# Digcn layers: three bias products folded into one that takes turned row sums

### What is the reference?

```python
u = einsum('bid,bjd->bij', h, h) / sqrt(D)
delta = softmax(u) * adjacency
attn = delta / (sum(delta, -1) + 1e-10)
hl = h @ wl.T + b_l
hs = h @ ws.T + b_s
hr = h @ wr.T + b_r
ctx = (attn * upper) @ hl + diag(attn)[..., None] * hs + (attn * lower) @ hr
out = relu(layernorm(ctx) * g + beta)
```

### What was edited?

The bias products leave the three projections. VectorE makes two row sums of delta in place of one: the diagonal's (`SD`) and the lower part's (`SR`), each with a pass over 128 columns that accumulates; ScalarE makes the upper part's as the difference from the whole sum (`PART`, `SL`), the diagonal's weight `DG`, and copies the three sums in fp32r into rows of a tile `sums` of zeros, twice; GpSimd writes their low part into a third place. One step later TensorE turns the tile by a product with an identity of 128 columns (`turn`), placed between right and self projection, ScalarE copies the result to `sumsT`, ahead of its pass `t`, and the context product ends with a single bias product of 128 rows: `sumsT` by `core.bias`, which holds the bias rows three times (high twice, low once). The bias is thus no longer in hl, hs and hr.

```diff
 NB = 13
+AGAIN_ROW = 13
 LO_ROW = 32
+BIAS_ROWS = LO_ROW + NB
 HEAD_STEPS = 4
...
                 pe.wait_ge(core.sem("consts"), 8 + len(SCALARS))
-                pe.wait_ge(core.sem("bias_ready"), 2)
+                pe.wait_ge(core.sem("bias_ready"), 4)
                 run(pe, [s.tensor for s in stages])
...
         self.gain = sb("gain", [128, BO + 1, D])
+        self.sums = sb("sums", [128, N], fp32r)
+        self.turn = sb("turn", [128, N], fp32r)
         even = [weight_tiles(self.arena, f"even{m}", N if m == 0 else 0) for m in range(3)]
...
     sp.wait_ge(core.sem("bias_clear"), 1)
-    for p in (0, LO_ROW):
+    for p in (0, AGAIN_ROW, LO_ROW):
         sp.dma_start(core.bias_raw[p:p + NB], core.bias_in).then_inc(core.sem("bias_loaded"), 16)
...
-    act.wait_ge(core.sem("bias_loaded"), 2 * 16)
+    act.wait_ge(core.sem("bias_loaded"), 3 * 16)
     act.activation(core.bias[:, :], core.bias_raw[:, :], ACT.Copy).then_inc(core.sem("bias_hi"), 1)
...
         .then_inc(core.sem("bias_ready"), 1)
+    dve.tensor_scalar(core.turn[:, :], core.ident[:, :], 1.0, None, ALU.mult).then_inc(core.sem("bias_ready"), 1)
+    dve.tensor_scalar(core.sums[:, :], core.ident[:, :], 0.0, None, ALU.mult).then_inc(core.sem("bias_ready"), 1)
     for m in range(WEIGHTS[0][1]):
...
-DigcnTiles = namedtuple("DigcnTiles", "xT32 hL hR selfp delta dscr eT eTs z t sm")
+DigcnTiles = namedtuple("DigcnTiles", "xT32 hL hR selfp delta dscr eT eTs z t sm sumsT")
...
     delta = sb("delta", [128, 2, N])
-    dscr = sb("dscr", [128, N])
+    dscr = sb("dscr", [128, 2, N])
     eT = sb("eT", [128, 2, N])
...
     t = sb("t", [128, 2, D])
-    sm = sb("sm", [128, 2, 32])
-    return DigcnTiles(xT32, hL, hR, selfp, delta, dscr, eT, eTs, z, t, sm)
+    sm = sb("sm", [128, 2, 36])
+    sumsT = sb("sumsT", [128, N], fp32r)
+    return DigcnTiles(xT32, hL, hR, selfp, delta, dscr, eT, eTs, z, t, sm, sumsT)
...
 def digcn(core, prev, n, tiles, x_src, res_src, dst, bias, gain, closing, banks):
...
     S, T, B = ph.sem, ph.upto, ph.moved
+    sums = core.sums
     temper = float(D) ** -0.5
...
     x, res, adj, y, o = core.x, core.res, core.adj, core.y, core.o
-    (xT32, hL, hR, selfp, delta, dscr, eT, eTs, z, t, sm) = tiles
+    (xT32, hL, hR, selfp, delta, dscr, eT, eTs, z, t, sm, sumsT) = tiles
     MX, NM, ES, DS, RS, RI, DG = range(7)
+    PART = 7
     ST, AG, VE, RSTD, NMR = 8, 14, 16, 17, 18
     ST2, AG2, VE2, RSTD2, NMR2 = 20, 26, 28, 29, 30
+    SL, SD, SR = 32, 33, 34
...
     def project(pe, bank, m, c):
-        core.bias_product(pe, bank[:, 0:D], bias + m)
         for kt in range(KT):
             last = mm3(pe, bank[:, 0:D], [v[:, kt] for v in xT(c)],
-                       [w[:, kt] for w in weights[m]], False, kt == KT - 1)
+                       [w[:, kt] for w in weights[m]], kt == 0, kt == KT - 1)
         return last
...
                        kt == 0, kt == KT - 1)
-            if kt == 0:
-                pe.matmul(left_of(c), core.pick[:, bias:bias + 1].to_broadcast([128, 128]), core.bias[:, :],
-                          start=False, stop=False)
         return last
...
             project(pe, bR, 2, c).then_inc(S("hR_ps"), 1)
+        if is_live(K, c - 1):
+            pe.wait_ge(S("sums_lo"), T("sums_lo", K, c - 1))
+            pe.wait_ge(S("sumsT"), T("sumsT", K, c - 2))
+            pe.wait_ge(S("z"), T("z", K, c - 2))
+            pe.matmul(bC[:, 3 * N:4 * N], sums[:, :], core.turn[:, :], start=True, stop=True)\
+                .then_inc(S("sums_ps"), 1)
         if is_live(K, c):
...
             pe.wait_ge(S("hR_lo"), T("hR_lo", K, c - 1))
-            pe.wait_ge(S("z"), T("z", K, c - 2))
+            pe.wait_ge(S("sumsT"), T("sumsT", K, c - 1))
             mm3(pe, bC[:, 0:D], [v[:, 0] for v in eTs], [v[:, (c - 1) % 2] for v in hL], True, False)
-            mm3(pe, bC[:, 0:D], [v[:, 1] for v in eTs], [v[:, (c - 1) % 2] for v in hR], False, True)\
+            mm3(pe, bC[:, 0:D], [v[:, 1] for v in eTs], [v[:, (c - 1) % 2] for v in hR], False, False)
+            pe.matmul(bC[:, 0:D], sumsT[:, :], core.bias[:, :], start=False, stop=True)\
                 .then_inc(S("ctx"), 1)
...
     def scalar_inner(act, K, c):
+        if is_live(K, c - 1):
+            act.wait_ge(S("sums_ps"), T("sums_ps", K, c - 1))
+            act.wait_ge(S("ctx"), T("ctx", K, c - 2))
+            act.activation(sumsT[:, :], bC[:, 3 * N:4 * N], ACT.Copy).then_inc(S("sumsT"), 1)
         if is_live(K, c - 2):
...
             act.activation(hR[0][:, c % 2], bR[:, 0:D], ACT.Copy).then_inc(S("hR_hi"), 1)
+        if is_live(K, c):
+            act.wait_ge(S("diag"), T("diag", K, c, per=2, extra=-1))
+            act.activation(col(c, DG), col(c, SD), ACT.Copy, scale=col(c, RI)).then_inc(S("row_sums"), 1)
...
             act.wait_ge(S("self_ps"), T("self_ps", K, c))
-            act.wait_ge(S("diag"), T("diag", K, c))
+            act.wait_ge(S("row_sums"), T("row_sums", K, c, per=3, extra=-2))
             act.wait_ge(S("z"), T("z", K, c - 2))
             act.activation(selfp[:, c % 2], bH[:, 0:D], ACT.Copy, scale=col(c, DG)).then_inc(S("self"), 1)
+
+    def scalar_sums(act, K, c):
+
+        if is_live(K, c):
+            act.activation(col(c, PART), col(c, SD), ACT.Identity, bias=col(c, DS), scale=-1.0).then_inc(S("row_sums"), 1)
+            act.wait_ge(S("row_sums"), T("row_sums", K, c, per=3, extra=-1))
+            act.wait_ge(S("diag"), T("diag", K, c, per=2))
+            act.activation(col(c, SL), col(c, SR), ACT.Identity, bias=col(c, PART), scale=-1.0).then_inc(S("row_sums"), 1)
+            act.wait_ge(S("row_sums"), T("row_sums", K, c, per=3))
+            act.wait_ge(S("sums_ps"), T("sums_ps", K, c - 1))
+            if isinstance(K, int) and K == 0 and c == 0:
+                if prev:
+                    act.activation(sums[:, 0:BIAS_ROWS], core.ident[:, 0:BIAS_ROWS], ACT.Copy, scale=0.0)\
+                        .then_inc(core.sem("bias_ready"), 1)
+                act.wait_ge(core.sem("bias_ready"), 4 if n == 0 else n + 1)
+            for row in (bias, LO_ROW + bias):
+                act.activation(sums[:, row:row + 3], col(c, SL, 3), ACT.Copy).then_inc(S("sums_hi"), 1)
...
         if is_live(K, c - 1):
+            pool.wait_ge(S("sums_hi"), T("sums_hi", K, c - 1, per=2))
+            pool.tensor_tensor(sums[:, AGAIN_ROW + bias:AGAIN_ROW + bias + 3], col(c - 1, SL, 3),
+                               sums[:, bias:bias + 3].bitcast(fp32), ALU.subtract).then_inc(S("sums_lo"), 1)
             pool.wait_ge(S("eT_hi"), T("eT_hi", K, c - 1))
...
             dve.wait_ge(S("eT_lo"), T("eT_lo", K, c - 2))
-            dve.tensor_tensor(eT[:, 0], bE[:, 0:N], core.lower[:, :], ALU.mult).then_inc(S("eT_u"), 1)
+            dve.tensor_tensor(eT[:, 0], bE[:, 0:N], core.lower[:, :], ALU.mult)
             dve.tensor_tensor(eT[:, 1], bE[:, 0:N], core.upper[:, :], ALU.mult).then_inc(S("eT"), 1)
...
             dve.wait_ge(S("rinv"), T("rinv", K, c))
-            dve.tensor_tensor_reduce(out=dscr[:, :], in0=delta[:, c % 2], in1=core.ident[:, :],
-                                     scale=col(c, RI), scalar=0.0, op0=ALU.mult, op1=ALU.add,
-                                     accum_out=col(c, DG)).then_inc(S("diag"), 1)
+            dve.scalar_tensor_tensor(dscr[:, 0], delta[:, c % 2], 1.0, core.ident[:, :], op0=ALU.mult,
+                                     op1=ALU.mult, accum_out=col(c, SD)).then_inc(S("diag"), 1)
+            dve.scalar_tensor_tensor(dscr[:, 1], delta[:, c % 2], 1.0, core.lower[:, :], op0=ALU.mult,
+                                     op1=ALU.mult, accum_out=col(c, SR)).then_inc(S("diag"), 1)
...
         sync, (turned, projections, context),
-        (scalar_head, scalar_scores, scalar_inner, scalar_right, scalar_outer, scalar_self),
+        (scalar_head, scalar_scores, scalar_inner, scalar_right, scalar_outer, scalar_self, scalar_sums),
         (gpsimd_head, gpsimd_weights, gpsimd_inner, gpsimd_turned, gpsimd_outer, gpsimd_gain),
```

More of the change, by code:

```diff
@@ L93, in program @@
         late = (bank[0], bank[3], bank[1], bank[2], bank[5], bank[6])
-        d4 = digcn(core, e3, 4, last, scratch[3], None, scratch[4], bias=7, gain=0, closing=False, banks=late)
-        d5 = digcn(core, d4, 5, last, scratch[4], scratch[3], out, bias=10, gain=2, closing=True, banks=late)
+        d4 = digcn(core, e3, 4, last, scratch[3], None, scratch[4], bias=7, gain=0,
+                    closing=False, banks=late)
+        d5 = digcn(core, d4, 5, last, scratch[4], scratch[3], out, bias=10, gain=2,
+                    closing=True, banks=late)
         stages = [s.programs for s in (d0, a1, e2, e3, d4, d5)]
```

### What did one profiled run look like?

One profiled execution on the slowest core, in us unless ns is written; L12 is line 12 of the kernel. 1 busy time (PEld: TensorE's weight loads), 2 busy tenths in 40 slices (PEclk: granted clock), 3 DMA queues, 4 the chain that ended last, 5 costly groups with the idle time before them and its releaser, 6 DMA issues. The chain is left out here.

```text
span 2859.6 us, 74581 instructions
## 1 busy us (share of the span) xinstructions
PE 2803.2 (98%) x20096; PEld 2671.0 (93%) x20096; DVE 2306.5 (81%) x8607; ACT 1668.8 (58%) x4603; POOL 2093.5 (73%) x3054
## 2 busy tenths in 40 slices
PE   7999998999999999999999999999999999999997
PEld 7999997999999998999999999998999999999997
DVE  6888886899999996777777888887777777888887
ACT  4655555888888885444444555554544445555554
POOL 5877775777676776777777888887766667777776
PEclk9999999999999999999999999999999999999998
DMA  6434343333333334333334444444222223333432
GB/s 157 95 93 95 93 96 71 98 81 73 79 73 79 73 77 105 77 82 79 81 78 128 109 107 109 110 105 100 66 66 67 66 64 81 94 95 94 95 94 70
DMA packets 821654, 254.22 MB, mean 89 GB/s; under 512 B 670090, under 2 KB 819364, under 8 KB 821412
## 3 DMA queue, kind: packets, MB, share of 16 engines
q1 hardware_dynamic: 821540, 252.87, 37.2%
HBM read 177.18 MB, written 79.69 MB: 90 GB/s over the span
## 5 line engine op out<-in xcount | busy, mean ns | idle before, releaser
L419 PE MATMUL bank<-even_hi 128*128 128x384 f32 (+1 forms) x1152 | 421.2, 366 | 17.3 <-POOL even_lo L654 16.1
L420 PE MATMUL bank<-even_lo,even_hi 128*128 128x384 f32 (+1 forms) x1152 | 411.2, 357 | 0.0
L421 PE MATMUL bank<-even_hi,even_lo 128*128 128x384 f32 (+1 forms) x1152 | 411.0, 357 | 0.0
L1434 POOL TENSOR_TENSOR e_attn<-e_attn,hs_attn 128x384 f32<-128x384 f32 x256 | 204.0, 828 | 134.0 <-DVE hs_attn L1463 134.0
L1372 ACT ACTIVATE e_attn<-a_attn,hs_attn 128x128 f32<-128x128 f32 x768 | 297.5, 395 | 0.6 <-DVE hs_attn L1474 0.6
L419 PEld LDWEIGHTS bank<-even_hi 128*128 128x128 f32 x1152 | 217.2, 189 | 40.9 <-issue 16.0
L421 PEld LDWEIGHTS bank<-even_hi,even_lo 128*128 128x128 f32 x1152 | 217.0, 188 | 16.8
L420 PEld LDWEIGHTS bank<-even_lo,even_hi 128*128 128x128 f32 x1152 | 217.4, 189 | 5.4
L419 PE MATMUL bank<-last_hi 128*128 128x384 f32 (+1 forms) x576 | 209.8, 364 | 0.0
L420 PE MATMUL bank<-last_lo,last_hi 128*128 128x384 f32 (+1 forms) x576 | 204.9, 356 | 0.0
L421 PE MATMUL bank<-last_hi,last_lo 128*128 128x384 f32 (+1 forms) x576 | 204.6, 355 | 0.0
(11 more groups left out here) (249 smaller groups left out, 10928.9 us busy)
## 6 DMA issues: line engine op xcount, KB each, us to landing
x<-scratch SPq DMA_DIRECT2D x1280, 48.0 KB, 2.3
scratch<-o SPq DMA_DIRECT2D x192, 192.0 KB, 2.3
res<-scratch SPq DMA_DIRECT2D x192, 192.0 KB, 2.4
adj<-adj SPq DMA_DIRECT2D x384, 64.0 KB, 2.0
scratch<-y SPq DMA_DIRECT2D x128, 192.0 KB, 1.9
x<-x SPq DMA_DIRECT2D x256, 48.0 KB, 2.3
res<-x SPq DMA_DIRECT2D x64, 192.0 KB, 2.4
out<-o SPq DMA_DIRECT2D x64, 192.0 KB, 1.9
```

Of the source, the lines that this page charges most:

```text
L419: pe.matmul(out, lhs[0], rhs[0], start=first, stop=False)
L420: pe.matmul(out, lhs[0], rhs[1], start=False, stop=False)
L421: return pe.matmul(out, lhs[1], rhs[0], start=False, stop=last)
L1434: pool.tensor_tensor(ee, ee, m[:, RK, part].unsqueeze(2).to_broadcast([128, KT, N]), ALU.mult)\
```

### What were the times without the change?

| | |
|---|---|
| median of 3 runs | 2864.91 us (2856.37 to 2865.85) |
| the profiled execution's own time | 2861.34 us |
| its span | 2859.6 us |
| TensorE busy over the span | 2803.2 us (98%) |
| VectorE, ScalarE, GpSimd busy | 81%, 58%, 73% |
| mean granted TensorE clock | 0.992 of full speed |

### Did it help?

Faster: a run takes 1.3% less time than it did.

| | before | after |
|---|---|---|
| median | 2864.51 us (2856.37 to 2865.85, 4 runs) | 2826.04 us (2819.57 to 2831.89, 4 runs) |
| ratio | | 0.9869, 95% interval 0.9854 to 0.9884 |
| the profiled execution | 2861.34 us | 2829.49 us |
| its span | 2859.6 us | 2827.7 us |

A forecast was written before the change was run, and what follows sets the result against it. TensorE's matmul slots were taken to bound the Digcn layers: 0.24 us a graph over 64 graphs and three layers gives 46 us, less a few us lost. Predicted 2822 us, range 2806 to 2848.

The forecast's parts named there:

- matmul slots of TensorE in the Digcn layers: Digcn layers: TensorE never stops, so the number of its slots sets the step; 0.24 us a graph saved, 46 us.
- The prices: TensorE's products: 0.175 us for each of 384 columns, 0.11 us for the one of 128; 25 us in all if that doubles.
- the term that was mis-sized: Time lost beside TensorE's shorter step in the Digcn layers: "a few us", with TensorE still setting the pace.
- busy all the time in the first layer: First Digcn layer: TensorE taken as busy for all 300.00 us of a stretch, as in the other two layers.
- VectorE at 6.1 us a step: Closing layers: VectorE busy 6.1 of 6.74 us a step, with some 0.3 us of added work.
- little slack would be left: Closing layers: with a step 0.24 us shorter, little of VectorE's 0.63 us a step of waiting remains.
- this wait: VectorE's wait for TensorE's transpose, 0.63 us a step before, the slack expected to take the added passes.
- The way to slower: Closing graphs: ScalarE's copy of the turned sums delays t and right half's copy; loop passes 6.98 us, 2878 us; slower 0.07.
- The step to be passed: Third Digcn layer before the change: 43 graphs in 300 us, a step of 6.98 us that a slower loop must exceed.
- ScalarE up to 5.4 us a step: ScalarE's busy time with six short passes added: from 4.0 to perhaps 5.4 us a step.

### Why was the prediction right, and where its sum was off?

**What set the result: matmul slots of TensorE in the Digcn layers.** The forecast said that TensorE runs there without a gap, so that a step is worth the sum of its matmuls. In the middle of the layers this was right, and it is the main cause of the gain: two products of 384 columns fewer a graph, and one of 128 more. With the three bias products left out and nothing in their place, the step fell from 6.946 to 6.407 us, 0.18 us a product, and the kernel took 2768 us. With the change it is 6.683 us, 0.263 us less (0.255 in the first layer), which would be 50.0 us over 3 x 64 graphs; the kernel went from 2864.5 to 2826.0 us, ratio 0.987.

**The prices.** The forecast took 0.175 us for a product of 384 columns and 0.11 for the one of 128, net 0.24 us a graph and 46 us in all. Measured were 0.18 us for each that went, 0.156 for the one that came (the changed kernel with that one left out has steps of 6.527 us in the second layer), and about 0.12 for the one that turns the sums: 0.125 by the ends of its neighbours, 0.120 by 0.539 - 0.156 - 0.263. So the gain in the middle of a layer was a tenth larger than forecast. The Trainium skill, page "TensorE: Matmul & The Clock Gate", section "Back-to-back issue gap", gives N / 2.4 + 2.5 ns for an isolated matmul of N columns at the full clock, which would be an estimate of 162 ns for 384 columns. The trace, with a granted clock of 1.00 in these stretches, is near it: 156 to 180 ns. For a stream of matmuls in a real kernel the same section has less than the formula, 131 ns at 512 columns; here products of 512 columns start 0.23 us apart (2003.21 and 2003.44 us in the kernel before), so the measurement decides, and the formula is the nearer of the two.

**What was given back: the term that was mis-sized.** The forecast allowed "a few us" for stalls, 3 us between its sum and its time. It was 50.0 - 38.5 = 11.5 us by the medians, and 18.5 us in the two profiled executions. This is the step of the forecast that missed. That the time came out within 4 us of the forecast is partly luck: the gain of a step was 4 us larger than forecast in all, and this made up for a part of the larger loss. The forecast looked only at the middle of the layers, where there is no stall. The loss lies at their edges and in the steps that carry extra work. The largest part is in the first layer, in the steps in which ScalarE and GpSimd also make the next layer's weights: these rose from 7.4 to 7.6 us, for three steps, to 8.5 us for five, 8.4 us more in all. The trace of the kernel before had a sign of it. The forecast took TensorE for busy all the time in the first layer too, but it is busy for 249.68 of 250 us there, and the gap lies in one of these steps. About half of that is due to where the change's own work stands: its short passes on ScalarE stand in front of the weights' high part, on a loop that runs from ScalarE's self read-out over the weights' high part, GpSimd's two weight passes, the inner statistics and ScalarE's t back to the read-out. With those passes moved behind the high part the slow steps fell to 7.76 us, and what they take above the middle's fell from 10.1 to 5.6 us. Putting the sums' low part ahead of the weights' passes on GpSimd, and nothing else, left them at 8.40 us. The rest can be laid to GpSimd's and ScalarE's old work: without any bias product and with no added pass four of those steps take 7.62 us, and they add up to 6.1 us above the middle's. A loss of that size came with a shorter step of TensorE even where nothing was added.

The first steps of the second layer cost 4.3 us more than they could: where TensorE had waited 1.1 us for the masked weights it waits 2.9 us for the sums, and what the rest of the 4.3 us is stays open. Another 4.2 us lie in the last steps of the first layer and at the border of the second and third. The last 1.6 us lie between the first and the second Digcn layer, in layers that are the same in both kernels. They took from 1483.0 to 1493.6 us in the six kernels that were profiled, which differ in the Digcn layer alone, so this part can't be put down to the change. All this was read from the traces and not tested, and the opening is not a fixed amount: its first distance was 13.30 us in the changed kernel, 12.54 with the sums' passes moved on ScalarE and 11.00 with them moved on GpSimd.

**The other engines.** The forecast put VectorE at 6.1 us a step and said that little slack would be left. It has 266.50 us in 300, which are 44.9 steps, 5.9 us each (0.16 us more than before, where the forecast had 0.3), and it waited for the transpose for 1.5 us in that stretch where it had waited for 27.2. So the forecast was right that this wait would nearly go, and the added work stayed beside TensorE. How close the runs show: with the bias product left out of the context of the changed kernel, and the step so brought to 6.53 us, TensorE waits in the third layer now and then for ScalarE's copy of the turned sums, 1.5 us in 300, and the mean step is 6.61. That leaves the changed kernel 6.683 - 6.611 = 0.07 us a step. Behind the copy stands VectorE: in nearly every fourth step its pass for the residual overlaps GpSimd's pass for the masked weights' low part and takes 1.1 us in place of 0.56. The forecast had no such collision. At 6.68 us a step it cost nothing: the same pass takes 0.87 us there in nearly every fourth step, and the step does not change.

**The way to slower.** It was to be a loop through ScalarE's copy of the turned sums, t and the right high part, longer than 6.98 us. It did not come about in the middle of any layer, where the step is 6.68 us. But it was a good place to look: the same copy is what TensorE waits for in the third layer when the step is made shorter. A loop through ScalarE did set the pace in the five slow steps, though another one than the forecast named: the passes that mattered there were those in front of the weights' high part. The step to be passed is also a little shorter than the forecast had it: the starts of the transposes give 6.946 us, and counting 43 graphs in 300 us gave 6.98.

**ScalarE's short passes.** The forecast gave ScalarE up to 5.4 us a step; it is 5.0. Its short passes cost more than their size suggests (groups of the changed kernel, third layer: busy, mean ns | idle before):

```profile
L686 ACT ACTIVATE sums<-sm_last 128x3 fp32r<-128x3 f32 x90 | 13.5, 198 | 1.4
L677 ACT ACTIVATE sm_last<-sm_last 128x1 f32<-128x1 f32 x45 | 13.3, 295 | 4.8
L674 ACT ACTIVATE sm_last<-sm_last 128x1 f32<-128x1 f32 x45 | 12.7, 282 | 0.0
...
L640 ACT ACTIVATE sumsT_last<-bank 128x128 fp32r<-128x128 f32 x45 | 12.5, 278 | 2.9 <-PE bank L595 2.4
```

Passes over a single column (L674, L677) take 282 and 295 ns, a copy of 128 columns 278, and the two copies of three columns 198 each. ScalarE's busy time in a step grew from 170.22 / 43.2 = 3.9 to 225.90 / 44.9 = 5.0 us. The Trainium skill, page "ScalarE: Activation LUTs", section "What ACT_TABLE_LOAD costs", says that an ACTIVATE with a per-partition bias takes about 280 ns and 0.833 ns a column; the trace agrees, with 282 and 295 ns for the two passes here that have such a bias (L674, L677).

### What carries over to other kernels?

Where one engine is busy without a gap, its slots can be traded for work on engines that wait for it, and the gain is read from the distance of one step to the next. It has to be looked at step by step, since a busy share of 98% before and after hid all the stalls named here. Look also at the steps that carry extra work, such as the next layer's weights: there another engine may set the pace, and short passes put at the end of a program's step delay what stands behind them. When a wait moves to another instruction and the step keeps its length, as 7.9 us of waits for the sums became 4.8 us for the masked weights while the step went from 8.53 to 8.40 us, it is likely to be part of a loop; find what runs around it before the order of one engine is changed.

### What did the hardware show that I had not expected?

- A product of 128 columns costs TensorE about 0.12 us, and one of 384 columns 0.156 to 0.18 us: a third of the columns for some 70% of the time. Making a product narrower saved little here, leaving one out saved all of it.
- The same bias product was worth 0.18 us in the projections and 0.156 us in the context. Its own distance to the next start is 0.17 to 0.18 us in both places, so the difference is in small shifts of the step's other matmuls; what makes them is open.
- Two passes on VectorE that replace one, 0.325 + 0.282 us for 0.344, raised its busy time by only about 0.16 us a step (5.78 to 5.94). Some 0.09 of it is not theirs: the pass for the residual rose from 0.559 to 0.651 us in the mean.
- VectorE's pass for the residual (two inputs of 384 columns) and GpSimd's pass for the masked weights' low part delayed each other in the third layer (the changed kernel, and the same without the context's bias product). Where GpSimd's had been under way for 0.03 to 0.3 us when VectorE's began, VectorE's ended 0.41 us after GpSimd's and took 0.87 to 1.13 us in place of 0.56. Where VectorE's began first, GpSimd's ended 0.60 us after VectorE's and took 0.74 to 1.15 us, against 0.74 alone.
- The same layers, unchanged, took 1483.0 to 1493.6 us in six executions of six kernels. That is more than what the two reorderings changed in the steps, so their worth could be read only from the steps.
